# A cross network on one core: TensorE starts a unit's matmuls when both transposed halves are there

**Profile.** The page is one execution under the profiler, slowest core; times in us unless marked ns, Lnnn a source line. Parts: engine busy times, 40 slices in busy tenths (PEclk is TensorE's granted clock), DMA queues, the critical chain, the costliest instruction groups (busy, mean ns, idle before and its releaser), DMA issues.

```text
span 1276.6 us, 22775 instructions
## 1 busy us (share of the span) xinstructions
PE 784.3 (61%) x10394; PEld 733.5 (57%) x10394; DVE 1167.1 (91%) x652; ACT 109.8 (9%) x390; POOL 4.3 (0%) x17
## 2 busy tenths in 40 slices
PE   7677566566566565666566556665565656566761
PEld 4666556555566555665565555654565556565761
DVE  5999999999899998988989899899998999999993
ACT  2000000000000000000000000000000011111110
POOL 1000000000000000000000000000000000000000
PEclk9777887887867868768778777688877788888676
DMA  9999999999999999999999999999999999999994
GB/s 369 424 409 429 424 431 431 430 432 430 431 430 432 430 432 430 432 430 431 431 431 431 431 431 431 430 432 430 432 430 431 430 429 427 429 428 427 429 414 177
DMA packets 37480, 537.74 MB, mean 421 GB/s; under 512 B 4192, under 2 KB 4192, under 8 KB 4800
## 3 DMA queue, kind: packets, MB, share of 16 engines
q1 hardware_dynamic: 37296, 536.89, 98.8%
q10 hardware_dynamic: 144, 0.30, 0.1%
HBM read 268.73 MB, written 268.44 MB: 421 GB/s over the span
## 4 chain that ended last, share of the span: by engine, by line
DMA 58%; DVE 33%; issue 4%; PE 2%; SPq 1%; ACTq 0%; ACT 0%; DVEq 0%
DMA tiles<-in_r_inputs_dram 48%; DVE tiles L286 17%; DVE blocks L262 16%; DMA out_dram<-tiles 9%; DMA tiles<-in_L_rec_b_dram 1%; PE dots L364 1%; SPq L156 1%; DVE scale L274 0%; PE dots L406 0%; PE strips L354 0%; ACTq L203 0%; PE scratch L344 0%; ACT spread L220 0%; PE turned L375 0%; DVEq L49 0%
## 5 line engine op out<-in xcount | busy, mean ns | idle before, releaser
L406 PE MATMUL dots<-blocks,weights 128*64 128x128 f32 x6528 | 557.2, 350 | 306.9 <-DVE blocks L262 306.9
L406 PEld LDWEIGHTS dots<-blocks,weights 128*64 128x64 f32 x6528 | 529.1, 186 | 327.3 <-DVE blocks L262 326.8
L262 DVE STREAM_TRANSPOSE blocks<-tiles 128x2048 f32<-128x2048 f32 x256 | 576.0, 2288 | 76.2 <-issue 64.9
L286 DVE SCALAR_TENSOR_TENSOR tiles<-tiles,scale,c_low 128x2048 f32<-128x2048 f32 x129 | 299.0, 2319 | 0.9
L286 DVE SCALAR_TENSOR_TENSOR tiles<-tiles,scale,scratch 128x2048 f32<-128x2048 f32 x129 | 299.8, 2325 | 0.0
L364 PE MATMUL dots<-blocks,weights 128*64 128x64 f32 x3328 | 140.9, 263 | 59.5 <-DVE blocks L262 49.0
L364 PEld LDWEIGHTS dots<-blocks,weights 128*64 128x64 f32 x3328 | 136.4, 177 | 64.2 <-issue 63.5
L220 ACT ACTIVATE spread<-dots,group_mask 128x128 f32<-128x128 f32 (+1 forms) x308 | 82.6, 351 | 1038.5 <-PE dots L406 850.7
L375 PE MATMUL turned<-layer_sel,spread 128*128 128x8 f32 x512 | 70.4, 260 | 93.8 <-ACT spread L220 93.8
L375 PEld LDWEIGHTS turned<-layer_sel,spread 128*128 128x128 f32 x512 | 63.8, 193 | 110.1 <-issue 80.6
L230 ACT ACTIVATE growth<-turned,ones 128x16 f32<-128x16 f32 (+1 forms) x77 | 20.9, 272 | 81.7 <-PE turned L375 81.7
(11 more groups left out here) (24 smaller groups left out, 11.6 us busy)
## 6 DMA issues: line engine op xcount, KB each, us to landing
tiles<-in_r_inputs_dram SPq DMA_DIRECT2D x128, 2048.0 KB, 30.3
out_dram<-tiles SPq DMA_DIRECT2D x127, 2048.0 KB, 25.9
out_dram<-tiles SPq DMA_DIRECT2D x4, 512.0 KB, 6.7
tiles<-in_L_rec_w_dram ACTq DMA_DIRECT2D x1, 96.0 KB
tiles<-in_L_rec_b_dram ACTq DMA_DIRECT2D x4, 24.0 KB
tiles<-in_L_rec_b_dram ACTq DMA_DIRECT2D x1, 96.0 KB
```

Source lines behind the costliest of these rows:

```text
L262: nc.vector.transpose(blocks[:, p % PLACES, :], source).then_inc(blocks_ready, 1)
L286: done = nc.vector.scalar_tensor_tensor(out=tile[:, at], in0=tile[:, at], scalar=scale[:, u % 2, t, L - 1:L], in1=c, op0=ALU.mult, op1=ALU ...
L406: last = nc.tensor.matmul(dots[at:at + KM * Q, :, :, :], weights[:, c * CH // Q + k:c * CH // Q + k + KM, :], place[:, :, k * Q:(k + KM) * Q],
```

**Old kernel.**

| | before |
|---|---|
| median time | 1278.24 us (1278.2 to 1278.53) |
| the profiled execution | 1278.38 us, span 1276.6 us |
| VectorE (DVE) busy | 1167.1 us, 91% of the span |
| TensorE (PE) busy | 784.3 us, 61% |
| ScalarE (ACT) busy | 109.8 us, 9% |
| mean granted TensorE clock | 0.785 of full |
| queue of the tiles' transfers | 98.8% of 16 engines' span |
| moved | 537.74 MB, 421 GB/s |

**Reference program.**

```python
# B, D, L = 16384, 4096, 6; all float32
def _L0_rec_ref(inputs, w, b):
    x0 = inputs
    def step(x, wb):
        wi, bi = wb
        xw = jnp.matmul(x, wi)          # (B, 1)
        x_new = x0 * xw + bi + x
        return (x_new, None)
    x, _ = jax.lax.scan(step, inputs, (w, b))
    return x
```

**Change tried.** TensorE's wait for transposed pieces now stands once for two pieces, and asks for both of them. In the last unit each piece still has its own wait. The matmuls, their order, and the signals that they give are the same. The number of the piece is passed to the function, and the place in the buffer is taken from the half.

```diff
-            def single_dots(u):
+            def single_dots(pieces, last_unit=False):
                 for h in range(2):
-                    p = pieces_before(u) + h
-                    pe.wait_ge(blocks_ready, p + 1)
+                    if h == 0 or last_unit:
+                        pe.wait_ge(blocks_ready, pieces + (h + 1 if last_unit else PLACES))
                     for k in range(0, PIECE // Q, KM):
...
-                                                blocks[:, p % PLACES, k * Q:(k + KM) * Q],
+                                                blocks[:, h, k * Q:(k + KM) * Q],
...
-            single_dots(0)
+            single_dots(pieces_before(0))
...
-            def single(u):
+            def single(u, pieces, last_unit=False):
                 pe.wait_ge(dots_spread, u * G)
-                single_dots(u)
+                single_dots(pieces, last_unit)
...
             for u in range(1, HEAD):
-                single(u)
+                single(u, pieces_before(u))
 
             with pe.Fori(1, n_pairs + 1) as n:
                 pe.wait_ge(dots_spread, n * G + (HEAD - 1) * G)
                 for c in range(PIECES_OF_PAIR):
-                    pe.wait_ge(blocks_ready, n * PIECES_OF_PAIR + c + 1)
+                    if c % PLACES == 0:
+                        pe.wait_ge(blocks_ready, n * PIECES_OF_PAIR + c + PLACES)
...
             for u in range(HEAD + n_pairs, n_units):
-                single(u)
+                single(u, pieces_before(u), u == n_units - 1)
```

**Estimate beforehand.** The prediction took the kernel to be bound by DMA between the prologue and the last unit, with nothing lost in a normal pair. It added 0.8 us from the prologue to 1278.2 us, giving 1279.0 us, range 1277.2 to 1283.0 us.

**Effect.** The kernel needs nearly the same time, 0.16% less.

| | before | changed |
|---|---|---|
| median time | 1277.63 us (1276.92 to 1279.72, 19 executions) | 1275.52 us (1274.12 to 1277.87, 19 executions) |
| ratio | 1 | 0.9984, 95% interval 0.9978 to 0.9991 |
| the profiled execution's span | 1276.6 us | 1275.2 us |
| mean granted TensorE clock | 0.785 | 0.768 |

A forecast was written before the change was run, and what follows sets the result against it.

The forecast's parts named there:

- The kernel is bound by DMA, at 431 GB/s and 19.7 us a pair: From prologue to last unit: DMA queues busy from 60 to 1240 us; VectorE's 18.6 us a pair leaves it 1.1 us idle.
- TensorE stands behind VectorE, so its work is free as long as growth (what VectorE's scan of a pair reads) comes in time: In the pairs: growth comes 6.6 to 10.0 us after the fourth transpose, and VectorE wants it after 10.1 us.
- A normal pair loses nothing: In the pair loop: the closing burst of two pieces takes 3.9 to 7.3 us, mostly 5.3, inside the DMA's 19.7 us.
- The prologue costs 0.8 us at the end: From 50 to 220 us: the first pair's scan comes 0.7 to 4.4 us later, about 2.5; 0.8 us reaches the end.
- A warmer TensorE could shorten the last unit by up to 1.5 us: In the last unit: a warmer TensorE could cut its 5.5 us by up to 1.5 us, giving 1277 us.
- The likeliest case, within 0.2%: Whole kernel: time within 0.2% of before, chance 0.75; faster by over 0.2% had 0.05, slower by over 0.2% had 0.20.

**Why the prediction was wrong.**

**The main cause.** The kernel lasts as long as the slowest of its 16 DMA engines takes, and the changed waits let that engine fall behind less. Undisturbed, an engine needs 4.862 us for its part of a 2 MB transfer. Counted against that pace, in 144 transfers of the pair loop the slowest lost 10.78 and 10.56 us in two traces in which a piece's matmuls start when that piece is transposed, and 9.20, 8.58, 8.47 and 8.36 us in four traces in which they start when both are: 2.0 us less in the mean. The median time fell from 1277.63 to 1275.52 us, by 2.1 us (ratio 0.9984, interval 0.9978 to 0.9991). With the joint wait in the pairs alone the ratio was 0.9989; with it in the single units alone it was 0.9999. With all waits kept and only their order swapped, so that the matmuls start jointly, it was 0.9983. So the joint start in the pair loop makes the gain. The intervals of the two halves (0.9980 to 0.9998 and 0.9990 to 1.0008) nearly meet, and each kernel but the changed one has one trace; the case rests on all of them pointing the same way, and most on the swapped waits (0.9974 to 0.9992).

**The kernel is bound by DMA, at 431 GB/s and 19.7 us a pair: right, but taken as one number.** This is the step that failed. The prediction read the queues as one resource with a fixed rate, so that nothing TensorE does could speed it up; for the gain of 2.1 us its sum had no term at all. The 431 GB/s is what 16 engines move together, and it is the same in both kernels. What ends a load is the last engine's part, and that engine was slower by about 75 ns in each 4.862 us before, and by 58 to 64 ns with the joint start, while the median engine lost next to nothing. The sign was in the page before: its last slice of 32 us moved 177 GB/s. The windows there show why: from 1264 us on the DMA share was 0.06 to 0.07, one engine of 16 at 25 to 29 GB/s with the compute engines idle. It is a sign of one slow engine and not the size of the gain, as this last stretch was 14 us long in both kernels. The Trainium skill, in DMA: Bandwidth & Descriptors, section "Why a DMA increments its semaphore by 16 and not by 1", says that the engines of a transfer finish independently and that only the full 16 means that the data landed. The trace agrees: the parts of the load of tile 105 landed over 16.2 us before (5.7 us for the first fifteen, 10.5 us more for the last) and over 14.4 us in the changed kernel. Perfetto Trace Analysis of the Trainium skill, section "Identifying the Most-Contended Engine", warns that 16 engines make the occupancy of DMA misleading. The traces agree: the queue's share was 98.8% before and 98.9% after, and neither tells that one engine was behind.

**TensorE stands behind VectorE, so its work is free as long as growth (what VectorE's scan of a pair reads) comes in time: right for the chain, wrong for the time.** With three quarters of the pairs' matmuls left out, the kernel took 1269.1 us against 1277.69 us, and the slow engine's loss in the 144 transfers fell from 10.8 to 3.5 us. Before, VectorE waited only 1.6 us for the pairs' matmuls and 0.9 us for growth, so no more than 2.5 us of those 8.6 us can have come through the chain. The rest of what these matmuls cost goes with the DMA engine that they disturb.

**A normal pair loses nothing: right.** The bursts of two pieces took 5.0 to 6.6 us in the timeline of the changed kernel, inside the 3.9 to 7.3 us foreseen, and the growth at 607.76 us came 2.6 us before its scan. VectorE waited for growth in the whole changed kernel 1.9 us, in six places, the longest 0.4 us; before it was 0.9 us.

**The prologue costs 0.8 us at the end: its local part was right, the cost at the end didn't show.** The scan of the first pair came 3.0 us later, within the 0.7 to 4.4 us foreseen. But the slow engine's loss up to the load of tile 33 was 7.4 and 7.6 us in the two traces with separate starts in the pairs, and 6.8, 7.3, 7.8 and 8.4 us in the four with joint starts, which is no clear cost.

**A warmer TensorE could shorten the last unit by up to 1.5 us: its matmuls were shorter, and it was worth nothing that shows.** The last 128 matmuls took 4.19 us in the changed kernel (granted clock 1.00 in that window, 2.4 GHz) and 5.50 us before, and the last update ended at 1253.98 us and not at 1256.38 us. Of these 2.4 us, 1.6 us were there already when the unit's transposes began (1239.80 and not 1241.38 us). But the stores that one DMA engine still owed ran on to the end of the span in both, 1275.2 and 1276.6 us. Two runs take the term apart. With the joint wait in the single units alone the last 128 matmuls took 4.19 us too, and the time was that of before (ratio 0.9999). With the joint wait in the pairs alone they took 5.96 us, and the gain was there; with the swapped waits they took 6.24 us, and the span was 1273.6 us, 3.0 us under that of before.

**The odds.** The likeliest case, within 0.2%, is what came, with the ratio 0.9984. The range ended at 1277.2 us because the sum had no term that could lower the time but the last unit's, which in full gives 1276.7 us and so lies already under the range. The time came 1.7 us under the range and 3.5 us under the forecast of 1279.0 us. Of these 3.5 us, 2.1 us are the gain without a term, 0.8 us the prologue's cost that didn't show, and 0.6 us the start of the sum: it began at 1278.2 us, the median of three executions, where that of 19 was 1277.63 us.

**What stays open.** How TensorE holds up one DMA engine was not settled. The packets themselves show that they took longer. Over the stretch of the 144 transfers all packets of 16 KB together took 11.7 and 12.0 us more than 611 ns each with the separate starts, 9.5, 9.6, 9.8 and 11.0 us with the joint starts, and 7.0 us with a quarter of the pairs' matmuls. With the separate starts four fifths of this extra time fell into TensorE's bursts, which fill 56% of the stretch. With the joint starts it was 56% to 64% of it in bursts of 54% to 56%, so hardly more than their share of the time, and the bursts as such don't explain what is left. The loss isn't a matter of the number of TensorE's instructions alone: a quarter of the matmuls left a third of it (3.5 us), but joint starts took 2.0 us from it with every matmul kept. It doesn't fall with the columns that the matmuls move: with half of them in each matmul, and all instructions kept, the slow engine lost 11.0 us in the first 108 transfers and not 7.8 us. That their pace matters would fit this, but it is only argued. The kernel with half the columns took 1286.4 us; its slow engine lost 18.7 us in the 144 transfers, but 4.5 us of that the median engine lost too, as all 16 slowed down for some 150 us, for a reason that is open. Whether the recording of the trace itself takes part was not tried: every execution has its span and its granted clock on record, so no time here stands for a run without recording.

**What to carry to other kernels.**

When a kernel is bound by DMA, look at the last windows before the end: a DMA share of one sixteenth there means that one engine has a backlog. How much of it can be won isn't read from its length, which was 14 us in both kernels here; the landings of the 16 parts, counted against the undisturbed pace, show where the engine falls behind. An aggregate rate that doesn't change is then no proof that nothing can change, and TensorE work that is off the chain of waits can still cost time: without three quarters of the pairs' matmuls the kernel was 8.6 us of 1278 faster. A change of a fifth of a per cent needs a run of each half of it alone, since two traces would have fitted the story of the last unit just as well.

**What was unexpected of the hardware.**

- One DMA engine of 16 lost about 75 ns in each 2 MB transfer, 10.8 us in 144 transfers, while the median engine lost 0.16 us; it ended 14.1 us after the others.
- Its loss hung on TensorE's work: 10.8 us with all matmuls, 3.5 us with a quarter of them, 18.7 us with all of them at half the columns, of which the median engine lost 4.5 us too.
- With half the columns in every matmul of the pairs the kernel was slower, 1286.4 us against 1278.0 us, though TensorE had less to do (95 us and not 122 us in 200 us). Part of that is a stretch of some 150 us in which all 16 DMA engines were slower (421 down to 403 GB/s); its cause is open.
- When TensorE's matmuls started two pieces at a time in the pairs, with the same matmuls, that engine lost 8.4 to 9.2 us and not 10.6 to 10.8 us.
